# Attention steps: the first look moves between the halves of the weighing, and the maxima's product moves by one step

## The diff under test

In a step with jobs in the looks' ring, the weighing is now in halves, and all late jobs but the last stand between them; the last stays behind the fourth score. A step with one late job has the two halves in direct succession. The product of a group's maxima goes from two steps ahead of the group's first step to one step ahead of it (`LOOK_AHEAD` is 4).

```diff
     for n in range(NGR):
-        at_step[due[n] + 2 if n else -1].append((("mx", n), "act"))
+        at_step[first_step[n] - 1].append((("mx", n), "act"))
...
                 for job in early[max(0, len(early) - 2):]:
                     make(job)
+                late = between[len(early):]
+                if s >= LAG:
+                    weigh(s - LAG, 0, WEIGH_HALF)
+                for job in late[:len(late) - 1]:
+                    make(job)
                 if s >= LAG and between:
-                    weigh(s - LAG)
-                elif s >= LAG:
-                    weigh(s - LAG, 0, WEIGH_HALF)
+                    weigh(s - LAG, WEIGH_HALF, T)
                 for m in range(lead, HG):
                     score(s, m)
                     if s >= LAG and not between and m == lead:
                         weigh(s - LAG, WEIGH_HALF, T)
-                for job in between[len(early):]:
+                for job in late[len(late) - 1:]:
                     make(job)
```

## What the kernel has to compute

```python
q = _heads(x @ Wq + bq); k = _heads(x @ Wk + bk); v = _heads(x @ Wv + bv)   # 16 heads of 16
att = einsum('bhqd,bhkd->bhqk', q, k) * scale            # T = 512 queries
att = where(causal, att, -inf)                           # self attention only
y = einsum('bhqk,bhkd->bhqd', softmax(att), v)
yc = einsum('bhqk,bhkd->bhqd', softmax(einsum('bhqd,bhkd->bhqk', qc, kc) * scale), vc)   # 1,601 keys
x = x + (y + yc) @ Wp + bp
...
x = x + late_cross_attention(layernorm(x), ctx_512)      # same shape, 1,601 keys
x = x + experts(layernorm(x))
```

## Baseline

| | us |
|---|---|
| median of 3 runs | 878.13 (876.5 to 880.09) |
| the profiled execution's own time | 877.95 |
| its span, slowest core (core 2) | 876.3 |
| spans of the 8 cores | 869.8 to 876.3 |
| TensorE matmul busy | 779.6 (89%) |
| VectorE busy | 471.4 (54%) |
| ScalarE busy | 460.2 (53%) |
| GpSimd busy | 164.9 (19%) |
| maxima of the looks, VectorE (first, last) | 144.2, 117.1 |
| exponentials, ScalarE (first, last) | 135.7, 112.0 |

### Profiler output for the unedited kernel

How to read it: one execution, slowest core, us unless ns; L and a number is a source line. 1 busy time by engine, 2 the same in 40 slices (tenths; PEclk the granted TensorE clock), 3 DMA queues, 4 the chain that set the end, 5 groups by cost and what they waited for, 6 DMA issues and landing times. The chain is left out here.

```text
span 876.3 us, 16390 instructions; the slowest of 8 cores (869.8 to 876.3 us)
## 1 busy us (share of the span) xinstructions
PE 779.6 (89%) x4872; PEld 379.8 (43%) x4891; DVE 471.4 (54%) x797; ACT 460.2 (53%) x998; POOL 164.9 (19%) x233
## 2 busy tenths in 40 slices
PE   5989999999888978898998998988799998996998
PEld 2434323223232344456665555643222222243898
DVE  3258777875771035765365455338978886014221
ACT  4436766776667823443446145233368877941221
POOL 5330211321302103321050230120100101103200
PEclk9979999999999999999999999999989999998999
DMA  7898200201002209100000000059200266008000
GB/s 153 136 181 138 29 16 29 55 30 29 13 2 63 73 17 291 25 1 1 1 1 1 2 1 1 1 96 167 30 1 2 15 193 206 14 1 198 20 1 13
DMA packets 55025, 49.21 MB, mean 56 GB/s; under 512 B 22313, under 2 KB 46014, under 8 KB 54942
## 3 DMA queue, kind: packets, MB, share of 16 engines
q1 hardware_dynamic: 54942, 48.16, 25.0%
HBM read 40.48 MB, written 6.05 MB: 53 GB/s over the span
## 5 line engine op out<-in xcount | busy, mean ns | idle before, releaser
L896 DVE TENSOR_REDUCE first_mx<-first_ps 128x2 f32<-128x1024 f32 (+4 forms) x136 | 144.2, 1096 | 51.5 <-PE first_ps L975 34.8
L867 ACT ACTIVATE first_prob<-first_ps 128x512 f32<-128x512 f32 (+4 forms) x272 | 135.7, 563 | 37.2 <-PE first_ps L1003 27.0
L896 DVE TENSOR_REDUCE last_mx<-last_ps 128x2 f32<-128x1024 f32 (+1 forms) x104 | 117.1, 1179 | 22.3 <-PE last_ps L975 22.1
L867 ACT ACTIVATE last_prob<-last_ps 128x512 f32<-128x512 f32 (+1 forms) x208 | 112.0, 599 | 28.6 <-PE last_ps L1003 27.8
L1003 PE MATMUL last_ps<-last_late_qpack,last_late_kpack 112*128 112x512 bf16 (+1 forms) x208 | 66.4, 391 | 3.8 <-ACT last_prob L867 2.3
L1003 PE MATMUL first_ps<-first_cross_qpack,first_cross_kpack 112*128 112x512 bf16 (+1 forms) x208 | 65.1, 383 | 3.0 <-ACT first_prob L867 1.0
L1018 PE MATMUL last_ps<-last_prob,all_late_vals 128*17 128x512 f32 (+3 forms) x536 | 58.6, 509 | 1.1 <-ACT last_work L851 0.9
L1018 PE MATMUL first_ps<-first_prob,first_cross_vals 128*17 128x512 f32 (+2 forms) x496 | 56.7, 529 | 0.7 <-ACT first_work L851 0.6
L1961 PE MATMUL local_ps<-local_hnT,local_w 128*128 128x256 f32 (+1 forms) x192 | 46.2, 392 | 1.7 <-DVE local_hnT L1793 1.1
L1003 PEld LDWEIGHTS last_ps<-last_late_qpack,last_late_kpack 112*128 112x128 bf16 (+1 forms) x208 | 17.0, 99 | 70.8 <-issue 68.9
L975 PE MATMUL first_ps<-first_cross_kpack,first_cross_qpack 48*128 48x512 bf16 (+1 forms) x256 | 37.5, 342 | 10.1 <-DMA first_cross_qpack<-cross_qspill 4.9
(11 more groups left out here) (337 smaller groups left out, 1257.8 us busy)
## 6 DMA issues: line engine op xcount, KB each, us to landing
tail_w<-in_L_ffn_W SPq DMA_DIRECT2D x8, 1024.0 KB, 12.5
first_cross_kpack<-cross_kspill SPq DMA_DIRECT2D x24, 200.1 KB, 6.3
last_late_kpack<-late_kspill SPq DMA_DIRECT2D x24, 200.1 KB, 7.2
moe_w<-in_L_ffn_W SPq DMA_DIRECT2D x8, 512.0 KB, 8.3
local_w<-in_L_ffn_w SPq DMA_DIRECT2D x2, 1364.0 KB
late_kspill<-first_beside_parts SPq DMA_DIRECT2D x6, 300.8 KB, 3.1
first_work<-first_den_spill SPq DMA_DIRECT2D x28, 64.0 KB, 2.0
first_cross_qpack<-cross_qspill SPq DMA_DIRECT2D x24, 64.0 KB, 4.8
```

Of the source, the lines that this page charges most:

```text
L867: nc.scalar.activation(prob[0:rows, i % PROBS, q0:T], ps[0:rows, SCORE_BANK + i % S2_RING, q0:T], ACT.Exp, scale=SCALE).then_inc(exp_done, 1)
L896: nc.vector.tensor_reduce(out, src, AX_X, ALU.max).then_inc(jobs.taken["dve"], 1)
```

## On the chip

Change in run time: +1.1%.

The kernel takes 888.9 us with the change (median) against 879.1 us before; the ratio is 1.0113, with a 95% interval of 1.0078 to 1.0148. It is slower by about 10 us. Some executions of a kernel are disturbed and run some per cent longer, as one here did with 947.65 us; such executions are counted in the median of 888.9, but in no ratio and in no other time of this text.

The account below looks back on a forecast made before the run. It took the loop through three score banks as the bound, with VectorE as the other limit. From 878.1 us it added 15 for slower steps in both attentions and took off 7.5 for the product: 886 us, range 868 to 897.

Parts of the forecast that it names:

- The loop gets the split and the look inside it, 3.0 us at its full and 2.95 likely, against 2.70: Late attention, steps with two looks: 2.60 + 0.15 + 0.27, about 3.0 us, some 2.95 with slack, against about 2.70.
- the slack I allowed: Late attention's score loop: slack in the third score would make the step some 2.95 us instead of about 3.0.
- Two halves of the weighing cost 0.15 us more than the whole: Weighing on TensorE: each half holds it 0.57 us, two of them 0.15 more than the whole's 0.99.
- The first stage loses 7 us by 28 plain steps, and steps with causal scores or key and value jobs are neutral: First attention: 0.25 us more on about 28 steps; small causal scores, or key or value jobs beside looks, change nothing.
- VectorE's idling mostly ends: Late attention: issuing the first look earlier ends most of VectorE's idling, 16.5 us over 64 maxima.
- The product's later place gives 7.5 us back: Maxima's product one step later: TensorE's 0.81 us wait for GpSimd goes, ten times at most; 7.5 us taken off.

## Looking back

### Why the prediction was right, and where its terms were off

The main cause of the measured slowdown, 1.0113 times, is the look placed inside a loop of dependences. The fourth score of a step, its exponential, the third score of the next step (which reuses that exponential's PSUM bank), the weighing and the next fourth score form a chain. Before, steps took 2.60 us, TensorE's own sum of work, and 2.79 in turn, where VectorE held the second look; the chain was 0.03 us shorter than 2.60. (A look is the product that gives VectorE the scores' maxima ahead of time; the weighing multiplies the values with the exponentials.) With a look between the weighing's halves the chain takes 3.02 us, in every step with two looks and full scores of the last attention. With the looks' move alone the kernel took 1.0120 times the time before, so this one edit holds the whole loss. With the same instructions in an order that puts the fourth score ahead of the look, and one more buffer for its exponential, the step fell to 2.84 us and 32 steps of the last attention from 98.6 to 92.4 us. Before the change they took 89.7. So the loop is about 6 of the 9 us; the other 3 are TensorE's own sum, which with the halves and the single looks has two more changes between kinds of matmul in a step (2.84 us against 2.60). The reordered kernel still took 1.0038 times the time before.

Point by point:

- *The loop gets the split and the look inside it, 3.0 us at its full and 2.95 likely, against 2.70.* The mechanism and the size are right; it was 3.02, so the slack I allowed wasn't there. Its terms were a little off and cancelled: the chain began at 2.57 and not 2.60, since TensorE's own sum and not the chain had set 2.60, the halves added 0.13 and not 0.15, and the look 0.32 and not 0.27. I had counted 0.25 us a step on 32 steps of the last attention, 8 us. By the looks' move alone 32 steps lost 8.9 us, 0.28 a step with the few that hold a product; the rest of the attention's 10.3 us lies in its first and last steps, where the clock differs from core to core.
- *Two halves of the weighing cost 0.15 us more than the whole.* The size was near (two of 0.56 against 0.99), the reason wrong. With the halves side by side they took 0.99 us together and the kernel took 1.0015 times the time before, no measurable difference. The extra is paid where TensorE goes from one kind of matmul to another: scores follow one another at about 0.22 us, but 0.32 pass from a score to a look.
- *The first stage loses 7 us by 28 plain steps, and steps with causal scores or key and value jobs are neutral.* This term was mis-sized, and its sign was wrong: the looks' move alone took 1.7 us off the first stage, 1.0 between cores whose clock fell in neither kernel. Only 11 steps, not 28, went from some 2.70 to 3.03 us, 3.9 us in all. The others were not neutral: many had been held by VectorE and gained. Two steps around a key job went from 7.04 to 6.40 us, and eight causal steps late in the stage from 27.3 to 25.8 (again without a fall of the clock). Those steps are where an earlier look is worth something.
- *VectorE's idling mostly ends.* It did not in the last attention. Its idle time per pair of maxima rose, from 0.52 to 0.64 us (16.5 us over 64 maxima, 19.2 over 60): a slower loop makes fewer looks, however early the first of a pair stands.
- *The product's later place gives 7.5 us back.* This term was far too large. TensorE's waits before the twelve products (of the maxima, which GpSimd prepares) were 5.0 us in all before, the last attention's first left aside, and not 7.5. With the product's move alone 2.9 us of them stayed, now for VectorE, and the kernel took 0.9985 times the time before, at most 0.4% less. With the looks' move alone, the product where it was, none of them was left: the slower steps had taken the wait away, and with both moves the loss is the same (1.0113 and 1.0120). So the two moves' effects can't be added up, as my sum did. The two stages' scores took 6.1 us less with the product's move alone, but a good part of that is the clock, which fell on fewer cores within them; over the whole kernel the mean granted clock was 0.977 against 0.982, and what that took back stays open.

The first stage's 7 us did not come and neither did the product's 7.5 us of gain; the two errors cancel, which is why 886 us stood so near to 888.9. The mechanism and the step's length are shown; the agreement of the total is luck.

The clock explains a spread and not the result: the 32 steps that lost 8.9 us ran at the full granted clock in both kernels, but for some 0.3 us at their start on two cores. After an idle time of 1.88 us behind the last maxima's product two of eight cores ran 10.2 us at 1.2 GHz and two 3.4 us; the latter two had also been longer at 1.2 GHz in the stage's first steps, 10.2 us against 6.8 on the others. These four took 159.4 to 160.0 us for the last attention where the others took 156.7. With the looks' move alone no core of the profiled execution had the 10.2 us behind the product, and the loss was the same. The Trainium skill, page "TensorE: Matmul & The Clock Gate", section "HAM oscillation — how this bites in real kernels", says that waits of TensorE can throw it back to the slow clock, after which work starts cold. The trace agrees on four cores, whose granted clock went to 0.50 behind the wait of 1.88 us; on the other four the same wait left it at 1.00.

### What to carry to other kernels

Before moving work into a gap of a busy engine, write down the loops of a step through its rings of buffers (which score needs the bank that which exponential frees) and add what is moved to each loop it falls in; an order that keeps the longest chain's producer ahead of the filler can have the same instructions at less time, here 2.84 us instead of 3.02. Such a reordering may close another loop: here it needed one more buffer, without which the step stayed at 3.00 us. Two changes that remove the same wait, one by its place and one by slowing the loop around it, can't have their gains added. Count steps by what binds them, as the same edit gained where VectorE bound and lost where the ring of score banks did.

### What the hardware showed that I had not expected

- Splitting a weighing in two adjacent halves cost nothing measurable: 16 matmuls in 0.99 us, like 8 of twice the width. A change of kind costs about 0.1 us each way (0.32 us from a score to a look, 0.22 from score to score). The Trainium skill, page "TensorE: Matmul & The Clock Gate", section "The mechanism" of its part on packing, says that weight loads overlap running matmuls only when they go to other row groups of the array. The traces agree in so far as the load for a look behind a weighing starts with the look itself, at 694.02, 0.42 us after the load engine's last work, and not ahead of it. They don't agree for scores: the two loads from 692.51 on are done by 692.63, though the second score, to the same 112 rows, starts at 692.75, 0.22 us behind the first. So the load of one score runs beside the score before it, and here the measurement decides. That loads are the cause of the 0.1 us wasn't tried.
- Cores with the same program and the same wait of 1.88 us got different clocks afterwards: 1.00 throughout on four, 0.50 for 3.4 us on two and for 10.2 us on two. A kernel timed by its slowest core pays for the unlucky one. The same kernel's first steps of a stage took 10.7 us on two cores and 13.2 to 13.6 on six, by a stretch of 6.8 us at 1.2 GHz, so two kernels are better compared by their steps at equal clock than by a stage's whole time.
